# Decay loads in two halves of 64 rows, products of zeros on TensorE, and a redrawn order

**Profile.** One profiled execution on the slowest core, in us unless ns is written; L12 is line 12 of the kernel. 1 busy time (PEld: TensorE's weight loads), 2 busy tenths in 40 slices (PEclk: granted clock), 3 DMA queues, 4 the chain that ended last, 5 costly groups with the idle time before them and its releaser, 6 DMA issues.

```text
span 1038.6 us, 30736 instructions
## 1 busy us (share of the span) xinstructions
PE 890.4 (86%) x12744; PEld 846.2 (81%) x12744; DVE 627.3 (60%) x1502; ACT 358.7 (35%) x716; POOL 244.5 (24%) x234
## 2 busy tenths in 40 slices
PE   3858579998859997998999988799887987699998
PEld 3848568998759996998889988799876976698998
DVE  5454367684826756576666748466574786477742
ACT  5262042432503334242523335143342442123431
POOL 2022123220312202332312213331142043321110
PEclk9978679999989999999999999899898988899999
DMA  8013322213233101322224113331032223330000
GB/s 260 29 37 114 95 82 87 64 54 80 60 104 106 46 19 51 106 90 66 58 69 135 42 54 78 115 89 49 10 98 76 73 85 102 107 91 2 1 12 31
DMA packets 64392, 76.03 MB, mean 73 GB/s; under 512 B 10782, under 2 KB 46750, under 8 KB 64256
## 3 DMA queue, kind: packets, MB, share of 16 engines
q1 hardware_dynamic: 64256, 74.08, 25.7%
HBM read 56.75 MB, written 17.30 MB: 71 GB/s over the span
## 4 chain that ended last, share of the span: by engine, by line
PE 48%; DMA 16%; issue 15%; SPq 8%; DVE 7%; ACT 3%; POOL 2%; ACTq 0%; DVEq 0%; POOLq 0%
PE bank L1092 14%; PE bank L1093 12%; PE bank L1094 12%; DMA dm<-f_scratch 9%; SPq L438 4%; DMA parts_scratch<-pc 2%; DMA arena<-parts_scratch 2%; SPq L456 2%; PE bank L1250 2%; PE bank L1127 2%; DMA f_scratch<-fTz 1%; DMA c_scratch<-cum 1%; PE bank L1310 1%; PE bank L1329 1%; PE bank L1289 1%
## 5 line engine op out<-in xcount | busy, mean ns | idle before, releaser
L1092 PE MATMUL bank<-wo_hi,r_h 128*128 128x256 f32 x512 | 151.2, 295 | 19.4 <-DVE r_l L835 17.4
L643 ACT ACTIVATE r_h<-bank 128x512 fp32r<-128x512 f32 x128 | 76.4, 597 | 252.9 <-PE bank L1127 181.5
L1092 PE MATMUL bank<-xT_hi,wi_hi 128*128 128x256 f32 x512 | 151.2, 295 | 2.5 <-DVE r_l L835 2.4
L1093 PE MATMUL bank<-wo_hi,r_l 128*128 128x256 f32 x512 | 147.2, 288 | 0.0
L1094 PE MATMUL bank<-wo_lo,r_h 128*128 128x256 f32 x512 | 147.1, 287 | 0.0
L1093 PE MATMUL bank<-xT_hi,wi_lo 128*128 128x256 f32 x512 | 146.6, 286 | 0.0
L1094 PE MATMUL bank<-xT_lo,wi_hi 128*128 128x256 f32 x512 | 146.4, 286 | 0.0
L835 DVE SCALAR_TENSOR_TENSOR r_l<-bank,r_h 128x512 fp32r<-128x512 f32 x128 | 87.4, 684 | 87.0 <-ACT r_h L643 86.8
L1012 DVE TENSOR_TENSOR_SCAN dm<-dm,diag 128x512 f32<-128x512 f32 x64 | 78.6, 1229 | 67.2 <-DMA dm<-f_scratch 67.1
L1092 PEld LDWEIGHTS bank<-wo_hi,r_h 128*128 128x128 f32 x512 | 100.0, 195 | 23.4 <-issue 19.8
L1092 PEld LDWEIGHTS bank<-xT_hi,wi_hi 128*128 128x128 f32 x512 | 100.3, 196 | 4.7 <-DVE r_l L835 3.1
(11 more groups left out here) (157 smaller groups left out, 2152.5 us busy)
## 6 DMA issues: line engine op xcount, KB each, us to landing
dm<-f_scratch SPq DMA_DIRECT2D x64, 256.0 KB
arena<-parts_scratch SPq DMA_DIRECT2D x96, 128.0 KB, 3.3
arena<-parts_scratch SPq DMA_DIRECT2D x96, 64.0 KB, 3.2
arena<-parts_scratch SPq DMA_DIRECT2D x32, 192.0 KB, 3.2
x<-in_x SPq DMA_DIRECT2D x16, 256.0 KB, 3.0
parts_scratch<-pa SPq DMA_DIRECT2D x64, 64.0 KB
parts_scratch<-pb SPq DMA_DIRECT2D x64, 64.0 KB
parts_scratch<-pc SPq DMA_DIRECT2D x64, 64.0 KB
```

Of the source, the lines that this page charges most:

```text
L643: nc.scalar.activation(flat(r_h[:, n]), U[use % 2][:], ACT.Relu).then_inc(f_rh, 1)
L1092: nc.tensor.matmul(dst, lh, rh, start=first, stop=False, **more)
L1093: nc.tensor.matmul(dst, ll, rh, start=False, stop=False, **more)
```

**Starting point.**

| | before |
|---|---|
| time, median of 3 runs | 1038.27 us |
| the profiled execution's own time | 1040.67 us |
| span of the profile | 1038.6 us |
| mean granted clock of TensorE | 0.939 of full speed |
| TensorE matmul busy | 890.4 us (86%) |
| VectorE busy | 627.3 us (60%) |
| ScalarE busy | 358.7 us (35%) |
| GpSimd busy | 244.5 us (24%) |
| loads dm<-f_scratch | 64, 256.0 KB each |

**Reference program.**

```python
x = x + 0.5 * ffn(layernorm(x))        # top-1 of 8 experts: a shared 256->1024->256 MLP with a rank-4 LoRA per expert
x = x + attn(layernorm(x))
x = x + 0.5 * ffn(layernorm(x))

def attn(x):
    h = rmsnorm(x, ln1_w)
    q, k, v = h @ wq, h @ wk, h @ wv                      # 16 heads of 16
    i_gate = exp(clip(h @ wi + bi, -10.0, 10.0))
    f_gate = sigmoid(h @ wf + bf)
    def step((C, n), t):
        C = f[t] * C + i[t] * outer(v[t], k[t])           # a 16x16 state for each head
        n = f[t] * n + i[t] * k[t]
        return C @ q[t] / max(abs(n @ q[t]), 1.0)
    x = x + scan(step) @ wo
    h2 = rmsnorm(x, ln2_w)
    return x + (silu(h2 @ w_gate) * (h2 @ w_up)) @ w_down
```

**Patch.** Each load of the decays becomes two loads, each of 64 rows, and the waits on them count 32 in place of 16. A new stream W on TensorE consists of 40 steps (WARM) of 4 products of zeros, 240 columns wide, into columns 272 to 511 of bank M, which nothing reads; one more such product is the first instruction of TensorE. All 40 steps stand in the first part of TensorE's order. ScalarE begins with an activation of one column. The order of all engines is drawn anew; of it only the first lines of TensorE's are shown.

```diff
--- before.py
+++ after.py
@@ -31,6 +31,7 @@
 UNITS = TILES * NG
 DMBUFS = 3
 VBUFS = 3
+WARM = 40
 SLOTS = 6
 STACK = SLOTS * HD
 XBUFS = 4
@@ ORDER @@
 ORDER = {
     "PE": """
-        3G U G 4U V U V 2U V 2U V 2U V 4U 3V 2G 6U G U G 2U 2G 6U V 3U V 2U V U V 3U S U V Y S V 2U S 2V 3M S 2Y M G 2S Y G M 5U M U G U M 3Y 2S G M U M G 2U
...
+        5W 2G U 2W G 2W U G 4W 5U 2V 2U 2V W 3U V U V 3U V W V 14W 2G 6U W G U W G 2W 2U G U G 4U V 3U V U W 3U V Y V 2U S W U 2V U S M 2U W V W V S 2M S Y M
...
@@ -170,6 +171,8 @@
         headmask = sb("headmask", [P, HH * HV])
         prio = sb("prio", [P, TILES, E])
         zero = sb("zero", [P, 1])
+        spare = sb("spare", [P, 1])
+        blank = sb("blank", [P, 2], BF16)
         minus_half = sb("minus_half", [P, 2 * TILES])
 
         def pair(name, shape):
@@ -257,7 +260,7 @@
 
 
         s_ident, s_route, s_bias, s_const = sig("ident_loaded"), sig("route_loaded"), sig("bias_loaded"), sig("const_loaded")
-        s_setup, s_half, s_zero = sig("setup_done"), sig("half_bias_done"), sig("values_cleared")
+        s_setup, s_half, s_zero, s_blank = sig("setup_done"), sig("half_bias_done"), sig("values_cleared"), sig("blank_cleared")
         s_x = [[sig(f"x_loaded{n}_{h}") for h in range(2)] for n in range(XBUFS)]
         s_o = [sig(f"x_stored{n}") for n in range(XBUFS)]
 
@@ -462,7 +465,7 @@
                     sp.wait_ge(a_fTs, b + 1)
                     if b > 1:
                         for g in range(DMBUFS):
-                            sp.wait_ge(d_fb[g], 16 * len(range(g, UNITS * (b - 1), DMBUFS)))
+                            sp.wait_ge(d_fb[g], 32 * len(range(g, UNITS * (b - 1), DMBUFS)))
                     for j in range(TILES):
                         sp.dma_start(f_d[b % 2, j].rearrange("m h t -> h m t"), fTz[32 * j:32 * j + H].rearrange("h (m t) -> h m t", m=2)
                                      ).then_inc(d_f, 16)
@@ -501,8 +504,9 @@
                         else:
                             sp.wait_ge(a_P, n - DMBUFS + 1)
                             sp.wait_ge(a_wv, n - DMBUFS + 1)
-                        src = f_d[b % 2, j, :, GH * g:GH * (g + 1)].rearrange("m h t -> m (h t)")
-                        sp.dma_start(dm[:, n % DMBUFS], src.unsqueeze(1).to_broadcast([2, TH, GH * TH])).then_inc(d_fb[n % DMBUFS], 16)
+                        for m in range(2):
+                            src = f_d[b % 2, j, m, GH * g:GH * (g + 1)].rearrange("h t -> (h t)")
+                            sp.dma_start(dm[TH * m:TH * (m + 1), n % DMBUFS], src.partition_broadcast(TH)).then_inc(d_fb[n % DMBUFS], 16)
                         yield
 
             merge("SP", {"H": H_(), "X": X_(), "O": O_(), "A": A_(), "K": K_(), "F": F_(), "C": C_(), "E": E_()})
@@ -606,6 +610,9 @@
         @block.scalar
         def _(act):
             def H_():
+
+                act.wait_ge(s_setup, 1)
+                nc.scalar.activation(spare[:], zero[:], ACT.Identity)
                 done = 0
                 for name, stage, src, hi, lo, factors, const in weights:
                     act.wait_ge(s_w[name], 16 * len(loads_of[name]))
@@ -795,6 +802,7 @@
             v = nc.vector
 
             def H_():
+                v.memset(blank[:], 0.0).then_inc(s_blank, 1)
                 v.memset(zero[:], 0.0).then_inc(s_setup, 1)
                 v.memset(fTz[:], 0.0).then_inc(s_setup, 1)
                 v.memset(fg[:], 0.0).then_inc(s_setup, 1)
@@ -1008,7 +1016,7 @@
 
             def D_():
                 for n in range(BLOCKS * UNITS):
-                    dve.wait_ge(d_fb[n % DMBUFS], 16 * (n // DMBUFS + 1))
+                    dve.wait_ge(d_fb[n % DMBUFS], 32 * (n // DMBUFS + 1))
                     v.tensor_tensor_scan(dm[:, n % DMBUFS], dm[:, n % DMBUFS], diag[:], 0.0, ALU.mult, ALU.add).then_inc(a_D, 1)
                     yield
 
@@ -1361,7 +1369,20 @@
                     done.then_inc(a_wo, 1)
                     yield
 
-            merge("PE", {"U": U_(), "V": V_(), "G": G_(), "S": S_(), "M": M_(), "Y": Y_()})
+            def blank_product(first):
+                nc.tensor.matmul(M[:, 2 * P + 16:4 * P], blank[:, 0:1].to_broadcast([P, P]), blank[:, 0:1].to_broadcast([P, 2 * P - 16]),
+                                 start=first, stop=True, skip_group_check=True)
+
+            def W_():
+
+                for _ in range(WARM):
+                    for _ in range(4):
+                        blank_product(False)
+                    yield
+
+            pe.wait_ge(s_blank, 1)
+            blank_product(True)
+            merge("PE", {"W": W_(), "U": U_(), "V": V_(), "G": G_(), "S": S_(), "M": M_(), "Y": Y_()})
 
 
 # ---- launch: one core; the host only lays the arrays out ----
```

More of the change, by code:

```diff
@@ L93 @@
     "PE": """
-        3G U G 4U V U V 2U V 2U V 2U V 4U 3V 2G 6U G U G 2U 2G 6U V 3U V 2U V U V 3U S U V Y S V 2U S 2V 3M S 2Y M G 2S Y G M 5U M U G U M 3Y 2S G M U M G 2U
-        G U 2M 2U Y U Y 3U Y 2U 2V M 2V Y 3U Y 2U V 2U G U V G 2V 4U S 2U 2V Y U V U G 2U M G S U V U G U V G V S M S M 5U V 2U V Y U 2V 6U 2V U G 2V G U Y 2U
-        Y 3U S M U 2M G Y S Y G 2U S Y G M 2U G 2M S 3U Y 3U V Y U V U V Y 2M V S M 2U Y U Y U S V 2U V G 2U 2V U G 5U V 2U 2V Y G M 2S U G M 2U G U V U G 2V
-        3U V M 2U V U V 3U V 2U V 2U V G U Y U G 2V 2U Y 2U Y U S M U 2M Y S U G Y G Y S U M S U M G M 2U G 3U Y U M V Y 2U Y M 3U M V U Y V Y V 2U V 2U G V
@@ L98 @@
[L98 to L101, removed]
@@ L102 @@
-        U G U V U M 2U V 2U S V U V U G 2U Y S 2U V G V U V U 2M 2U Y 2U 2Y 3M G S U 2Y S U M G U 2S Y M G U M U Y M G U Y 2U Y V U M 2S M 3U V Y U V U Y U V
-        U Y M S M S G M 2U V U Y 2U Y V Y 2M S V S M V 2U Y G U Y S M S Y M 3U M 2V Y U Y V Y U 3M 2U Y U Y V U V G V U G 4U V U V U V G 3U G U V G U V G U V
-        5U V U V U G U 2V G 3U V 2U G V U G 2U 2V 5U 2V 4U 2V 4U V 2U 3V""",
-    "DVE": """
[L106 to L116, removed]
@@ L117 @@
-    "ACT": """
[L118 to L124, removed]
+        5W 2G U 2W G 2W U G 4W 5U 2V 2U 2V W 3U V U V 3U V W V 14W 2G 6U W G U W G 2W 2U G U G 4U V 3U V U W 3U V Y V 2U S W U 2V U S M 2U W V W V S 2M S Y M
@@ new lines @@
+        Y W S Y 2G 2U M S U W 2U M G U Y M U S Y S M W G U Y U G U M G U 2M 2U Y 2U Y U V U Y 2U V M U S U Y 2V 2U Y U V 2U G 2V 2U G V U S U Y 2U V U V U V G
+        2U S U G S M 2U V G M U V G M V 3U V 4U 2V U V 3U Y 3U 2V U G 2V G U Y 2U Y 3U M U M S M S G Y M U Y G Y S M S U G 2U M G 3U Y 3U V Y U V U Y U V 2M S
+        M V Y 2U Y 5U 2V S G 2V 2U G U S 3U V U 2V U M G U Y S G 2U M G U V M V G S V 6U V U V U V U V 3U Y U G 2V U G 3U 2V U Y 3U Y 2M 2U M G Y M 2S U Y G Y
+        S U M G M 2U G 4U Y 2U V Y 2U Y V 3M 2U Y V Y V 2U V U G U V 2U V U V U G U S Y S 3U 2V S U V U G 2U V G 2U M G M S V U G V M 3U V 2U V 2U V 2U V U Y
@@ new lines @@
+        U V U G 2U V U G 2V U Y 2U Y 3U M S M U 2S M G Y M U Y G M Y U G M 2U G S 4U V 2U Y V Y U V U M Y U S 2M U V Y U Y 3U V U G U V U 2V 2U G 3U Y 2V U S
+        V U G 2U G M V U G M S U S U M G 2V 5U V 2U V U 2V 2U Y U V 3U V U G 2V G Y 2U S 2U Y U 2M S M 2U G 3Y 2M S G S 2U M G 2U M G U Y 3U Y U V Y U V 2U M
+        S M S U V U Y V Y 2U V U G 3U V G 2V U S 3U M 2U 2V Y 2U V G 2M 2S 2U G U V U S G V U G 2M V 3U V 2U V U Y 3U V G V 4U 2V U G U Y V U V U Y 4U M Y U M
+        G S Y U G Y S M G M 2U G 4U Y 2U V Y V 4U Y M 2V U 2M S 2U Y U Y S U V U V G U V U G V M 3U V 2U Y S V U M V S 3U G 2U 2V G U V U M 2U Y 2U Y M Y S M
@@ new lines @@
+        U M S G Y U G Y S Y S U 2M G U M U G M Y U Y 2U Y M 3U V 2S M U Y V U V U Y V U Y S M S U 2M V 2U Y G 3U Y V M Y V S 2M S V 2U Y G U Y U M Y 2S U V U
+        2M V Y U Y V Y 2M U M U Y 2U Y U 2V G V U G 4U V U V U V G 3U G U V G U V G U V 5U V U G U 2V G 2U V 4U V G V 2U G V 2U V 2U V 3U V U V 2U V 6U 4V""",
+    "DVE": """
+        2G H 2G H G 2H 2G H G 2H R H R 4H 3R H R H R 2H 2R G R 2G H G H G H 2G R G R G 2R G R H 2R G 2R G H R H G 2H 2R G R 2H 3R 2D 3R D R G P 2Y P 2R D R G
+        P Y G Y G Y D Y P G Y D 2G R 2G 2R G P R D 2R P Y 2R D Y P G Y P R G Y 2R G 2Y R 2G R Y 2R Y R 2Y D Y 2G R P R Y R Y 2G 2R G R D G 3R 2G 2R Y G R P 3R
+        G Y 4R G 2R D R P R G 2R G R D 2G 3R D G R Y G R G P D 5R D G Y R G R Y R G Y 3R Y 2G R G R Y R P Y G Y R P G R Y R G R Y R 2G Y R Y D P 2R Y P G R 2Y
+        R Y R G Y R D G P G 2R G R D 2R G 5R P R 2G R 2G 3R D G 2R G R P Y 3R G R D G 3R P G R 2G Y R G Y D 2R D R D G R G Y R G 3R Y R 2G Y R G 2R Y P Y R Y
+        P G R 2Y R G 2R G 2R G 2Y G R D Y P R P 2Y G Y R D Y D Y G R Y 2G 4R G D 4R G 3R P 3R G Y R 3G P 3R Y R G 2R D G 3R G R G R P R 2G R D P R Y D G R G
+        3R D Y G 3R G R Y R G R 2G Y 2R G R P Y R 2Y P G Y 2R Y G 2R G 2R G D R G Y P R 2Y R D Y G P Y R D Y P Y 2R G Y G R G R G 4R D 5R G R G R G Y 2G 3R G
+        P 2R G 3R G R P Y R G 3R 2D R Y R 2G R G R P D R G R Y D R G R 2G R G R G Y R G Y R Y P 2R Y R Y P R Y G Y P R Y G Y 2R G 2R 2G Y R D P Y R D Y G R G
```

(24 more changed lines are left out.)

**Forecast.** The prediction took a chain of waits as the bound: TensorE 48%, DMA 16%, loads of the decays 9%, some 93 us. Its terms, 36 + 6 - 7 - 5 = 30 us less, gave 1008 us, range 982 to 1032.

**Outcome.** Run time went down by 9.7%.

| | before | after |
|---|---|---|
| median | 1040.26 us (4 runs) | 939.20 us (4 runs, 936.73 to 941.04) |
| ratio | 1 | 0.9035, 95% interval 0.8984 to 0.9086 |
| span of the profile | 1038.6 us | 937.4 us |
| TensorE matmul busy | 890.4 us | 875.8 us |
| span less TensorE busy | 148.2 us | 61.6 us |

What follows compares the result with a forecast made beforehand.

Steps and rivals of the forecast that it cites:

- The direction: Whole kernel: predicted faster, with chances of 0.81 faster, 0.13 within 1% and 0.06 slower.
- the mechanism of the load: Loads of the decays: outer dimension 2 lets 2 DMA engines carry each now, 16 each new half.
- The landing before: Whole 256 KB load of the decays: claimed to land 6.5 us after its issue, against 3.0 us for x.
- the price of the shorter landing: Waits for the decays: 3.5 in place of 6.5 us, 46% less; of 93 us, 43 at most, 36 counted.
- the loss at the lower clock: TensorE at 60 to 80 and 100 to 200 us: work at 1.2 GHz takes twice its time, about 14 us lost.
- The products of zeros: TensorE: could win back 6 us at the lower clock; 16 us of in-order work, 5 ahead of ready work.
- The early activation: Start of ScalarE: claimed to move nothing, as ScalarE idles then.
- The further issues of SyncE: SyncE queue: 64 further issues take 34 us of it, counted as 7 us back.
- The redrawn order: Rival: order and zeros ahead of ready work, shorter loads exposing the next wait; 33 us net loss, near 1055 us; slower 0.06.

**Why the prediction was wrong.**

The forecast was 1008 us, 30 less than before; the kernel takes 939.2 us. The direction was right, and so was the mechanism of the load: a pattern whose outer dimension is 2 makes it slow. Whole loads land in 8.5 us at the median and keep 0.13 of the 16 DMA engines busy, which is two of them; two halves of 64 rows land in 3.0 us each. Cut by columns instead, so that the outer dimension stayed 2, halves of the same 128 KB landed in 8.1 us and the kernel took 1045.95 us.

**The landing before was read from the wrong transfers.** The forecast took 6.5 us for a whole load of the decays. That figure is the median of two loads of a weight (6.0 and 7.0 us) that write the same tile at the start. The last update of the semaphore of each load of the decays comes 7.0 to 13.9 us after its issue, with a median of 8.5. That the slow load could be seen at all in a figure of other transfers was luck; the waits for the decays, 67.1 us of the scan's engine, were rightly read.

**The step that failed is the price of the shorter landing.** The forecast took the loads' share of the chain of waits (93 us), multiplied it by the part of the landing saved (46%), got 43 us "at most", and counted 36. With the split alone, in the old order, the kernel took 946.2 us beside 1039.0 for the kernel before: 93 us. With the right landing the same sum gives 3.5 in place of 8.5 us, 59% and 55 us, which is still too little. The bound was no bound, because it counted only waits for the decays themselves.

**The main cause is that the slow loads held up the transfers behind them.** Behind the fast halves, an unused transfer of 256 KB with an outer dimension of 2 brought the kernel back from 946.2 to 1025.3 us; the same transfer with an outer dimension of 128 brought it to 961.2 us. The difference, 64 us, belongs to a transfer that nobody reads. The loads of the stacks of q and k, which nobody changed, took up to 9.9 us to land in the kernel before, up to 6.0 with the split alone and up to 9.8 with the unused transfers of outer dimension 2. In the traces, TensorE's wait for the stacks of q and k fell from 27.1 to 4.3 us with the split alone and was 40.1 us with the unused transfers of outer dimension 2; the scan's wait for the decays, which the forecast priced, fell from 67.1 to 2.1 us and was only 19.5 us there. The Trainium skill (DMA: Bandwidth & Descriptors, "Queues, rings and completion order") says that each DMA engine works off the descriptors of a queue in order. The late landings behind a transfer on two engines agree with it. The 64 us leave some 30 of the 93 us; what the earlier decays are worth by themselves, the forecast's 36 us, was not measured alone.

**The clock gave back more than the forecast had for it.** The forecast had put the loss at the lower clock at 14 us in two stretches and let the products of zeros win 6 of it. With the split alone the time at 1.2 GHz fell from 127 us (2 x 0.061 x 1038.6) to 49 us (2 x 0.026 x 944.1), and TensorE's busy time for the same instructions from 890.4 to 867.5 us. That is 23 of the 94.5 us by which the span shrank; the other 72 are idle time. In the one hole that was read closely, from 102 to 110 us, TensorE stood idle, the clock fell to 0.50, and the work behind it still ran at that clock at 112 to 114 us. With the unused transfers of outer dimension 2 it is 119 us at 1.2 GHz (2 x 0.058 x 1023.0), and 51 us with those of outer dimension 128 (2 x 0.027 x 953.5).

**The products of zeros won nothing**, where the forecast had 6 us of gain and 5 of cost. Without them and the activation the new order took 938.2 us, at a ratio to the kernel before of 0.9036 against 0.9035. In the first 140 us they raised the clock from 0.91 to 0.93 and TensorE's busy time by 12.7 us. The two terms together, 1 us of gain, fit the measurement; neither was measured by itself.

**The early activation moved nothing**, as forecast, but not for the reason given, that ScalarE idles then. It is not ScalarE's first instruction: in the trace it runs at 11.65 us, behind four activations of xn and a cast, since the new order has other work of ScalarE first. The first table load stands at 7.91 us in the changed kernel and at 8.00 us without the activation, where it stood at 0.73 us before.

**The further issues of SyncE**, 34 us of its queue and 7 us of time in the forecast, were not measured by themselves. With the split alone the durations of all its issues add up to 368.7 us, 13.6 more than the 355.1 before: those of the decays took 39.7 us more, and the others 26.1 us less. What that cost in time is open. 64 further issues together with 16.8 MB of spread transfers cost 15 us (961.2 less 946.2).

**The redrawn order** was the forecast's way to a slower kernel, at 1055 us; its own 33 us over the kernel before would have been 1071. It did not come, and the forecast's sum had no gain for the order: the new order with the zeros gains 25 us with whole loads (1013.6 us) and some 7 us with halves. The two parts overlap: with whole loads the new order brings the scan's wait for the decays from 67.1 to 47.2 us, and the split alone brings it to 2.1.

**What to carry to other kernels.**

A transfer whose outer dimension is small can cost more than its own landing: others behind it in the queue land late as well, so price it by the waits for all transfers that are issued near it, whatever tile their rows name. A share of the chain of waits is not an upper bound for what a shorter transfer can save; look in the widest holes of TensorE for the transfer that ended them and for what was issued just ahead of it. A row of landings under a tile's name may hold other transfers of that tile: see which issues have one. Where holes bring the clock down, closing them pays once more, and products of zeros need not.

**What was not expected of the hardware.**

- An unused transfer of 256 KB, 64 times in the run, costs 15 us when spread over 128 rows and 79 us when its outer dimension is 2.
- Issues take longer with slow transfers in flight: the longest issue of a load of the stacks of q and k (224 of them) took 4529 ns before and 2127 ns with the split alone, with medians of 420 and 421 ns. All issues of SyncE add up to 452.5 us with the unused transfers of outer dimension 2 and to 406.1 us with as many of outer dimension 128.
- A half of 128 KB lands in 8.1 us at the median when it is cut by columns, hardly sooner than a whole load of 256 KB in 8.5 to 8.9 us. Two transfers of outer dimension 2 in flight together keep 0.13 of the 16 DMA engines busy, the share of one: they do not spread over more engines.
